# DLRM tower in fp32: layer blocks of eight matmuls, and pair masks read from gapped rows of ids, three of them ahead of the gram's copies

### What does this kernel compute?

```python
e = jnp.stack([tbl_0[ids[:, 0]], ..., tbl_26[ids[:, 26]]], axis=1)        # 2048 x 27 x 128
interactions = jnp.einsum('bfd,bgd->bfg', e, e)                          # the gram
x = interactions.reshape(B, F * F)[:, TRIL_IDX]                          # 351 pairs
h = jnp.concatenate([bottom, x, bottom], axis=1)                         # 607
h = jnp.maximum(h @ W_top1 + b_top1, 0.0)                                # 512
h = jnp.maximum(h @ W_top2 + b_top2, 0.0)                                # 256
y = h @ W_top3
```

### What does the change do?

1. **Layers.** TensorE runs each fp32 matmul as two passes, so a block `m` of layer 1 (1 + 3 matmuls of the program) is 8 in the trace, and layer 2 two such blocks. There is now one block ahead of each gram: block 2 in even halves, layer 3 and block 1 in odd ones. Behind the lookups there are two: blocks 3 and 0 in even halves, layer 2 in odd ones. The relus and the copy of `y` move with them on ScalarE; layer 2 of unit 6 goes behind the last gram, and the results of one layer 3 to another bank.
2. **Masks, form.** For pair lookups behind the front, the host lays the 1024 ids out as three rows of 343 with one id between rows (pitch 344), padded to 1029. VectorE reads the three rows and writes a mask of 1029 columns in one run; matmuls use the first 1024. (768, 512 and 256 become 771, 513 and 261.)
3. **Masks, place.** Of the five masks made in advance, three (`BEHIND`) are now made in the next half, between the copies of the transposes and the gram's copies.

```diff
+BEHIND = 3
+ID_ROWS = 3
+def gapped(size):
+    return -(-size // ID_ROWS) | 1
...
+                    written = len(ks) * size
+                    ids = hot_i[0:ROWS, n % SLOTS, 0:written]
+                    if is_gapped(n):
+                        run = gapped(written)
+                        ids = hot_i[0:ROWS, n % SLOTS, 0:ID_ROWS * (run + 1)]\
+                            .rearrange("p (r w) -> p r w", r=ID_ROWS)[:, :, 0:run]
+                        written = ID_ROWS * run
...
                     if len(ks) == 2:
-                        last = nc.vector.tensor_scalar(mask[0:ROWS, entry % MASKS, 0:2 * size], ids, row_of(ks[0], c), None,
-                                                       ALU.is_equal)
+                        last = nc.vector.tensor_scalar(mask_of(0), ids, row_of(ks[0], c), None, ALU.is_equal)
...
             def masks_behind_gram(h):
 
                 n = AFTER[h][0]
-                pair_used = entries_to(n + 1) + MASKS
-                make_entries(entries_to(n) + MASKS, pair_used)
-                copy_lookup(n)
-                for single in AFTER[h][1:]:
-                    make_entries(pair_used, entries_to(single + 1) + MASKS)
-                    copy_lookup(single)
+                made = entries_to(n) + MASKS
+                for n in AFTER[h]:
+                    needed = entries_to(n + 1) + MASKS - (BEHIND if n == AFTER[h][-1] else 0)
+                    make_entries(made, needed)
+                    copy_lookup(n)
+                    made = needed
+
+            def masks_ahead_of_gram(h):
+
+                end = entries_to(AFTER[h - 1][-1] + 1) + MASKS
+                make_entries(end - BEHIND, end)
...
                 for g in groups_of(h):
                     copy_transposed(h, g)
+                masks_ahead_of_gram(h)
                 copy_pairs(h)
...
                 if h % 2 == 0:
-                    if h >= 4:
-                        layer3(h // 2 - 2)
                     if h == 2:
                         pe.wait_ge(weights_loaded, 16 * WEIGHT_LOADS)
                         pe.wait_ge(w1_summed, 1)
-                    layer1(h // 2 - 1, range(2))
+                    layer1(h // 2 - 1, (2,))
                 elif h >= 3:
-                    layer2(h // 2 - 1)
+                    if h >= 5:
+                        layer3(h // 2 - 2)
+                    layer1(h // 2 - 1, (1,))
                 multiply_pairs(h)
                 for n in AFTER[h]:
                     look_up(n)
                 if h % 2 == 0:
-                    layer1(h // 2 - 1, range(2, 4))
+                    layer1(h // 2 - 1, (3, 0))
+                elif h >= 3:
+                    layer2(h // 2 - 1)
             for g in range(NG):
                 transpose(LAST, g)
+            layer3(TILES - 3)
+            layer1(TILES - 2, (1,))
+            multiply_pairs(LAST)
             layer2(TILES - 2)
-            multiply_pairs(LAST)
+            last_layer1_bottom()
+            layer1(TILES - 1, (2, 3, 0, 1))
             layer3(TILES - 2)
-            layer1(TILES - 1, range(4))
-            last_layer1_bottom()
             layer2(TILES - 1)
```

More of the change, by code:

```diff
@@ L81, with is_gapped @@
     LOOKUPS += [(ks, h + 1, min(WINDOW, LAST - h)) for ks in OWN[h % WINDOW]]
+ID_ROWS = 3
+def gapped(size):
+    return -(-size // ID_ROWS) | 1
+def is_gapped(n):
+    return n >= FRONT and len(LOOKUPS[n][0]) == 2
+ID_COLUMNS = ID_ROWS * (gapped(2 * WIDE) + 1)
+MASK_COLUMNS = 2 * WIDE + 8
 ENTRIES = [CHUNKS[ks[0]] * len(ks) // 2 for ks, _, _ in LOOKUPS]
@@ L170, in build @@
         parts = [sb(f"parts{k}", [128, PARTS, CHUNKS[k] * D], f32r) for k in range(HOT)]
-        mask = sb("mask", [128, MASKS, 2 * WIDE], f32r)
-        hot_i = sb("hot_i", [128, SLOTS, 2 * WIDE], i32)
+        mask = sb("mask", [128, MASKS, MASK_COLUMNS], f32r)
+        hot_i = sb("hot_i", [128, SLOTS, ID_COLUMNS], i32)
         rowid = sb("rowid", [128, 8 + 10], fp32)
@@ L288, in layer3_out @@
             _, _, size = unit_columns(u)
-            if u == TILES:
-                return gram_bank[0].rearrange("p q g -> p (q g)")[:, 0:size // Y_STRIPS]
+            if u in (TILES - 2, TILES):
+                first = 0 if u < TILES else TILE // Y_STRIPS
+                return gram_bank[0].rearrange("p q g -> p (q g)")[:, first:first + size // Y_STRIPS]
             return mlp_bank[1][:, 0, 0:size // Y_STRIPS]
@@ L340, in load_hot_ids @@
                 ks, _, wide = LOOKUPS[n]
-                size = len(ks) * wide * HALF
+                size = len(ks) * wide * HALF if not is_gapped(n) else ID_ROWS * (gapped(len(ks) * wide * HALF) + 1)
                 if n >= SLOTS:
@@ L398, in _ @@
                     load_bottom(h // 2)
[L399 to L400 removed]
+                    if h >= 6:
+                        store_y(h // 2 - 3)
                 load_x(h, range(0, len(BLOCKS), 3) if h == LAST else range(len(BLOCKS)))
@@ L404, in _ @@
                         load_hot_ids(n)
-            store_y(TILES - 2)
-            store_y(TILES - 1)
+            for t in range(TILES - 3, TILES):
+                store_y(t)
             sp.wait_ge(y_stored, 16 * TILES)
@@ L528, in _ @@
                 if h % 2 == 0 and h >= 4:
-                    copy_y(h // 2 - 2)
+                    relu2(h // 2 - 2)
+                elif h >= 3:
+                    if h >= 5:
+                        copy_y(h // 2 - 2)
+                    relu1(h // 2 - 1, 0)
                 copy_pairs(h)
[L531 to L534, removed]
                 if h < LAST:
@@ L546, in _ @@
                 nc.scalar.dma_start(out, src).then_inc(x_loaded[LAST % 2], 16)
+            relu2(TILES - 2)
+            relu1(TILES - 1, 1)
+            relu1(TILES - 1, 0)
             copy_y(TILES - 2)
-            relu1(TILES - 1, 0)
-            relu1(TILES - 1, 1)
             relu2(TILES - 1)
@@ L579, in make_masks, with mask_of @@
                             dve.wait_ge(col_full[fill % BANKS], fill // BANKS + 1)
-                    ids = hot_i[0:ROWS, n % SLOTS, 0:len(ks) * size]
+                    written = len(ks) * size
[5 more added lines that the diff above has]
+                        written = ID_ROWS * run
+                    def mask_of(at):
+                        out = mask[0:ROWS, entry % MASKS, at:at + written]
+                        return out if not is_gapped(n) else out.rearrange("p (r w) -> p r w", r=ID_ROWS)
                     if len(ks) == 2:
-                        last = nc.vector.tensor_scalar(mask[0:ROWS, entry % MASKS, 0:2 * size], ids, row_of(ks[0], c), None,
-                                                       ALU.is_equal)
+                        last = nc.vector.tensor_scalar(mask_of(0), ids, row_of(ks[0], c), None, ALU.is_equal)
                     else:
                         for i in range(2):
-                            last = nc.vector.tensor_scalar(mask[0:ROWS, entry % MASKS, i * size:(i + 1) * size], ids,
+                            last = nc.vector.tensor_scalar(mask_of(i * size), ids,
                                                            row_of(ks[0], 2 * c + i), None, ALU.is_equal)
@@ L735, in layer1 @@
                         pe.wait_ge(bottom_loaded[buf], 16 * (u // 2 + 1))
[L736 to L740, removed]
+                        if u > 1:
+                            pe.wait_ge(y_made, u - 1)
+                    if m == 0 and u > 0:
+                        pe.wait_ge(h2_made, u)
                     nc.tensor.matmul(layer1_out(u, m), w1[:, X_CHUNKS, m * 128:(m + 1) * 128], bottom[:, buf, at:at + size],
@@ L783, in layer3 @@
                 pe.wait_ge(h2_made, u + 1)
+                if u < TILES - 2:
+                    pe.wait_ge(h1_made, 2 * (u + 1) + 1)
+                elif u == TILES - 2:
+                    pe.wait_ge(gram_copied[0], STRIPS * used(HALVES * SETS, 0))
                 part = size // Y_STRIPS
@@ L855 @@
                 w1_pairs[row + j, i - first] = w_top1[D + a * (a - 1) // 2 + b]
-    hot_ids = np.zeros((len(LOOKUPS), 2 * WIDE), ids.dtype)
+    hot_ids = np.zeros((len(LOOKUPS), ID_COLUMNS), ids.dtype)
     for n, (ks, first, wide) in enumerate(LOOKUPS):
         part = ids[first * HALF:(first + wide) * HALF, [HOT_TABLES[k] for k in ks]]
-        hot_ids[n, 0:part.size] = part.T.reshape(-1)
+        part = part.T.reshape(-1)
+        if is_gapped(n):
+            run = gapped(part.size)
+            part = np.concatenate([part, np.zeros(ID_ROWS * run - part.size, ids.dtype)]).reshape(ID_ROWS, run)
+            part = np.pad(part, ((0, 0), (0, 1))).reshape(-1)
+        hot_ids[n, 0:part.size] = part
     w_top3 = np.asarray(inputs["W_top3"])
```

8 lines of the change are left out of this document (5 added, 3 removed).

### What did one profiled run look like?

The page is one execution under the profiler, slowest core; times in us unless marked ns, Lnnn a source line. Parts: engine busy times, 40 slices in busy tenths (PEclk is TensorE's granted clock), DMA queues, the critical chain, the costliest instruction groups (busy, mean ns, idle before and its releaser), DMA issues.

```text
span 406.9 us, 9147 instructions
## 1 busy us (share of the span) xinstructions
PE 355.6 (87%) x3669; PEld 305.4 (75%) x3669; DVE 231.5 (57%) x430; ACT 156.5 (38%) x337; POOL 293.9 (72%) x284
## 2 busy tenths in 40 slices
PE   0679888979997999989996999989997899869986
PEld 0678667858885888868885788868885798749876
DVE  1588985857747274858746173856746163816120
ACT  2245624225343244325352243425244153505342
POOL 5777887777777787777777777777778777777210
PEclk9999996999999899999999799999999899969999
DMA  7968952323414131323324222322513222322100
GB/s 194 249 183 218 269 149 69 116 78 82 149 53 129 55 86 57 117 72 109 126 58 124 54 73 67 115 79 78 144 53 100 57 74 65 85 72 68 32 21 2
DMA packets 20737, 40.50 MB, mean 100 GB/s; under 512 B 7128, under 2 KB 11428, under 8 KB 20696
## 3 DMA queue, kind: packets, MB, share of 16 engines
q1 hardware_dynamic: 11674, 21.64, 18.6%
q0 software_dynamic: 8960, 18.22, 16.5%
q10 hardware_dynamic: 62, 0.06, 0.1%
HBM read 36.81 MB, written 0.01 MB: 90 GB/s over the span
## 4 chain that ended last, share of the span: by engine, by line
PE 48%; POOL 33%; issue 11%; DMA 4%; DVE 2%; DVEq 1%; ACT 0%; ACTq 0%
POOL rows L311 31%; PE col_bank L686 17%; PE gram_bank L722 9%; PE mlp_bank L745 9%; PE col_bank L705 4%; PE mlp_bank L777 4%; DMA rows<-in_tbl,idx 4%; PE mlp_bank L741 3%; POOL h L322 1%; DVEq L589 1%; PE mlp_bank L787 1%; DVE mask L582 1%; DVE mask L586 1%; DMA idx<-in_gather_ids 1%; PE gram_bank L777 1%
## 5 line engine op out<-in xcount | busy, mean ns | idle before, releaser
L311 POOL DMA_INDIRECT rows<-in_tbl,idx x272 | 286.4, 1053 | 85.4 <-issue 79.5
L686 PE MATMUL col_bank<-mask,parts 125*128 125x512 f32 (+3 forms) x768 | 163.7, 374 | 16.5 <-DVE mask L582 16.5
L686 PEld LDWEIGHTS col_bank<-mask,parts 125*128 125x128 f32 x768 | 135.8, 198 | 39.0 <-DVE parts L623 15.6
L582 DVE TENSOR_SCALAR mask<-hot_i,rowid 125x1024 fp32r<-125x1024 int32 (+3 forms) x152 | 103.4, 681 | 20.0 <-PE col_bank L686 9.8
L617 DVE COPY pairs<-gram_bank 26x208 f32<-26x208 f32 x128 | 46.7, 365 | 79.4 <-PE gram_bank L722 58.0
L468 ACT ACTIVATE pairs<-gram_bank 26x208 f32<-26x208 f32 x128 | 44.3, 346 | 80.1 <-PE gram_bank L722 60.4
L705 PE MATMUL col_bank<-ident,rows 128*128 128x128 f32 x272 | 41.3, 290 | 27.4 <-DMA rows<-in_tbl,idx 14.3
L722 PEld LDWEIGHTS gram_bank<-eT 128*58 128x58 f32 x2048 | 56.9, 135 | 7.9 <-issue 7.6
L722 PE MATMUL gram_bank<-eT 128*58 128x52 f32 x2048 | 59.0, 218 | 2.4 <-ACT eT L438 1.6
L705 PEld LDWEIGHTS col_bank<-ident,rows 128*128 128x128 f32 x272 | 31.8, 147 | 36.2 <-DMA rows<-in_tbl,idx 17.1
L438 ACT ACTIVATE eT<-eH 128x256 f32<-128x256 f32 (+1 forms) x64 | 43.4, 790 | 17.8 <-DVE eH L599 16.9
(11 more groups left out here) (34 smaller groups left out, 75.6 us busy)
## 6 DMA issues: line engine op xcount, KB each, us to landing
hot_i<-in_hot_ids SPq DMA_DIRECT2D x13, 512.0 KB, 4.0
rows<-in_tbl,idx POOLq DMA_INDIRECT x272, 3.0
pairs<-in_tbl SPq DMA_DIRECT2D x8, 448.0 KB
hot_i<-in_hot_ids SPq DMA_DIRECT2D x8, 256.0 KB, 3.3
pairs<-in_tbl SPq DMA_DIRECT2D x2, 560.0 KB
bottom<-in_bottom SPq DMA_DIRECT2D x8, 128.0 KB, 4.0
hot_i<-in_hot_ids SPq DMA_DIRECT2D x2, 384.0 KB, 4.6
x<-pairs SPq DMA_DIRECT2D x16, 39.0 KB
```

The source lines that it names most:

```text
L311: pool.indirect_dma_start(out=rows_of(h, g)[:, i * D:(i + 1) * D], out_offset=None, in_=tables[GATHERED_TABLES[f]], in_offset=bass.Indirec ...
L582: last = nc.vector.tensor_scalar(mask[0:ROWS, entry % MASKS, 0:2 * size], ids, row_of(ks[0], c), None, ALU.is_equal)
L686: last = nc.tensor.matmul(col_bank[fill % BANKS][:, 0:size], parts[k][0:ROWS, part, c * D:(c + 1) * D], mask[0:ROWS, entry % MASKS, at:at ...
```

### How fast was the old version?

| | us |
|---|---|
| median of 3 runs (lowest to highest) | 411.26 (410.33 to 411.98) |
| the profiled execution, as timed | 408.87 |
| its span in the trace | 406.9 |
| mean granted clock of TensorE in it | 0.966 |

### Did it help?

Faster: a run takes 4.6% less time than it did.

| | before | with the change |
|---|---|---|
| median of 4 runs each (lowest to highest), us | 410.79 (410.22 to 411.98) | 392.31 (391.82 to 392.66) |
| the profiled execution, as timed, us | 408.87 | 392.5 |
| its span, us | 406.9 | 390.7 |
| mean granted clock of TensorE | 0.966 | 0.990 |

The ratio is 0.9538, with a 95% interval of 0.9509 to 0.9568: 4.6% faster. The forecast was 394 us, 388 to 407.

The account below looks back on a forecast made before the run. GpSimd's back-to-back gathers were taken as the bound, TensorE close behind. Gram 11 at 293.1, held gathers to 362.0, gram 15 at 366.6 and a 23.4 tail gave span 390; plus 4.4, 394 us (388 to 407).

Parts of the forecast that it names:

- Masks at one element a cycle: VectorE's full pair masks go from 0.76 to 1.30 us (bounds 0.76 and 1.6); VectorE busy 231 becomes 288 us.
- What the gathers get back: GpSimd gathers behind the front lose their stretch over wide pair masks: 20 us returned (bounds 0 and 26).
- The rival in which slow masks stretch gathers: Gather stretch stays and grows by 14 us with the longer masks: 426 us, chance 0.06.
- The rival in which the masks keep the fast form: Pair masks stay fast and gathers stretched, last gather at 379.5, gram 15 at 384.1: 412 us, chance 0.07.
- The wait in each gram: TensorE waits 1.25 us per gram (bounds 0 and 2.5), its fourth set held by copies behind three masks.
- The clock: TensorE from gram 1 to gram 11 regains 7.0 us lost to the lower clock level, 0.03 of 233.6.
- The sum: TensorE's terms from gram 1 to 11 total 224.5 us; gram 11 at 293.1, gram 15 at 366.6, span 390.
- Lookups: TensorE's lookups and transposes do not wait for VectorE's later masks: no cost, with 1 to 2 us of cover.
- The front: At the start, masks delay VectorE's eH copy and gram 1 by 2.2 us; half 1 waits 1.7 us more.
- The other queues: SP's x loads, held behind the next pair's ids until masks are done, cost nothing, with 2 us of cover.
- the ring: GpSimd may not start half h's gathers before gram h - 2 is done; after gram 11, 51 gathers reach 362.0.
- The rival in which the gram hides the masks: The gram's fourth set hardly waits, or masks take 1.23 us; GpSimd never held: 392 us or less, chance 0.23.

Follow-up runs that it names:

- the kernel with touching rows: The whole change, but the three id rows touch (pitch 343), so source and output are each one run of 1029: 409.95 us, ratio 0.9975.
- the form alone: Kernel before with only the gapped pair masks; old layer order, all masks behind the gram (`BEHIND = 0`): 444.15 us, ratio 1.0833.
- the new layers: The changed kernel with `BEHIND = 0`: gapped masks and new layer order, no masks ahead of the gram's copies: 416.99 us, ratio 1.013.
- The layers alone: Kernel before with only the new layer order; masks as before, one run of ids, all behind the gram: 413.43 us, ratio 1.0061.
- Three rows on both sides: The whole change, but masks are also written in three rows of 343 at pitch 344; wrong results, for timing only: 396.86 us in one run.
- The two variants: The change with `BEHIND = 2` and fast form for the first lookup behind the front: 390.58 us; same, with three masks ahead of grams 1 and 2: 390.40 us.

### Why was the prediction right, step by step?

- **Masks at one element a cycle.** Right: 1.30 forecast, 1284 ns measured; VectorE busy 287.4 us, 288 forecast. The rate taken from TENSOR_TENSOR held. The estimate by the cycle table of the Trainium skill (VectorE: DVE Perf Modes, its section on the TRN2 errata), 1.13 us, was too short.
- **What the gathers get back.** Right: 20 forecast, 21.2 measured, with nothing of it back while the masks keep their form. The rival in which slow masks stretch gathers fell with the 0.95 us over a mask of 1284 ns. The rival in which the masks keep the fast form is the kernel with touching rows, and it takes 409.95 us, with the last gather done at 379.1 and gram 15 at 385.08, where the rival has 379.5 and 384.1.
- **The wait in each gram.** 1.25 us was too much for most. From gram 1 to gram 11 it is 6.8 us in nine grams. Only three of them idle some 1.08 us (grams 3, 6 and 10), and gram 6 is the case as worked out: its copies start at 184.29, G + 3.05, and 3.9 us pass between its start and its fourth set (181.24 to 185.09) where 2.67 would do. The step counted one layer block between the transposes and every gram. Odd halves from 5 on have layer 3 there too, as at 204.01, 0.4 us; and behind a short half VectorE is done with its eT copies sooner. There the wait is 0.52 to 0.56. Each wait also ends a run of matmuls: with 2.77 and 1.06 for the two pieces a gram takes 0.21 longer than in one. The cost is 6.8 + 9 x 0.21 = 8.7 us, where 12.95 was forecast (10 x 1.25 + 0.45).
- **The clock.** Mis-sized the other way. 7.0 us were to come back; busy time fell from 219.28 to 215.47, of which layer 2 is 3.46, and 1.9 went the other way by the pieces of the grams. So about 2.3 came back, 4.7 less than forecast. The term took 0.03 of the whole stretch. By the trace before, 12.2 us of it lie at the lower clock, with TensorE busy in 10.6 of them; at twice the time for a matmul that costs 5.3 us at most. With the change 3.7 us are left at it, all in gram 1, which takes 5.51 us in place of 3.62. The two errors offset each other (4.2 and 4.7), which is why gram 11 came at 294.54, close to the forecast of 293.1. The sum was better than its terms, and that was luck.
- **Lookups.** Right in the body: no lookup waits for a mask once the front is over. In the front two wait, 0.25 and 0.20 us.
- **The front.** Right: gram 1 at 68.9, 68.6 forecast. TensorE waits 2.13 us for the eH copy there, and 1.6 inside gram 0.
- **The other queues.** Right on SP: no wait for x loads shows. Right on the ring: three holds of 1.6 to 2.6 us at grams 3, 7 and 11, 6.8 of the 8.3 us. The last gather starts at 362.30, where 362.0 was to be its end with landing apart; gram 15 comes at 367.62 (366.6) and the tail is 23.07 (23.4).
- **The rival in which the gram hides the masks**, 392 us or less, did not come true. Its price is near what another way to it takes: with two masks ahead of the gram it is 391.14 us.

Where the same model was used on the experiments, it missed more often. Behind the gram, the waits came about as expected (3.0 us a half in the form alone, 1.8 with the new layers), but the spans did not follow: 442 us at the median, with 403 to 412 expected, and 415 with 393 to 400. By its waits alone the first would have 406.9 + 37 - 14 = 430 us, so its sum was short even without the 8 us of matmuls at the lower clock. The layers alone have 411 us of span, above both theories (404 to 408, and 400 or less). Three rows on both sides have 395, between the two answers expected. The two variants have 389 and not 385 to 387. The change's own prediction stood because three masks ahead of the gram keep it out of the region of long waits. The profile's page shows it in one row: the granted clock dips once, in the slices from 59 to 78 us, and not again.

```profile
PEclk9999998799999999999999999999999999999999
```

### What carries over to other kernels?

When GpSimd's transfers are the bound, look at what VectorE does beside them: a slower form of a vector instruction can be the faster kernel, and a source of three gapped rows against one output run is enough to leave the two-port form. Give the slower instructions a place first: the same edit was worth -4.2% or +8.3%, by where three of eight masks stood in VectorE's queue. When two edits make room for the same queue, try each alone, since here one of them was worth nothing beside the other.

### What did the runs show of the hardware?

- Where a gather meets a mask in the fast form, or in the uneven one of 3 against 3, either side can pay. Under 96 masks of 763 ns (one run on both sides) gathers lose 20.3 us and masks next to nothing; under 96 of 1011 ns (three rows on both sides) gathers lose 7.6 us and masks as much. A gather that began half a microsecond ahead of the mask is stretched to 1.38 us in the first case and left at 0.94 in the second. This was not expected, and why is open.
- Half-width masks in the fast form (512 ns) stretch gathers too, up to 1.15 us (192.35); they are part of the 9.5 us over 272 x 0.94 that the changed kernel keeps. Taking them out of that form returned 2.6 us of gathers and cost 15.6 us of VectorE, a bad trade here.
- The fixed part of a mask is 0.21 us, the same in both forms within what rows show (1284 - 1029 x 1.047 = 207 ns; 763 - 515 x 1.047 = 224 ns).
